# Head mixing with the projection's input turned one group ahead and four row buffers; router logits in column strips

### Which function is being tuned?

```python
x = x + mamba(ln(x)); x = x + ffn(ln(x)); x = x + attn(ln(x)); x = x + ffn(ln(x)); x = x + lin(ln(x))
x = x + moe(ln(x)); x = x + mix(ln(x)); x = x + moe(ln(x))

def moe(x):                                   # E = 8 experts, 2 chosen
    scores = sigmoid(x @ gate_w); sfc = scores + gate_bias
    # the best two of four pairs of experts, then the best two experts among these
    w = 2.5 * top2(sfc) / sum(top2(sfc))
    return sum_k w_k * expert_k(x) + (silu(x @ sw_gate) * (x @ sw_up)) @ sw_down

def mix(x):                                   # per token: 16 heads of 16
    xn = layer_norm(x, ln1_w, ln1_b)
    q, k, v = xn @ q_w.T + q_b, xn @ k_w.T + k_b, xn @ v_w.T + v_b
    q, k = elu(q) + 1, elu(k) + 1
    kv = einsum('bhnd,bhne->bnde', k, v)      # summed over the heads of a token
    attn = einsum('bhnd,bnde->bhne', q, kv) / einsum('bhnd,bnd->bhn', q, k.sum(heads))
    x = x + attn @ o_w.T + o_b
    return x + gelu(layer_norm(x, ln2_w, ln2_b) @ fc_w.T + fc_b) @ proj_w.T + proj_b
```

### What was edited?

Head mixing, projection: two `xT` buffers; group g + 1 is transposed and copied out before group g is projected; VectorE takes moments of group g + 2, takes out group g, normalises group g + 2, then applies the elu of group g. Four row buffers in place of two; SyncE loads the first four halves (the first two groups) within the projection, after the store of the third group. Mixture of experts, both times: the router's weights are padded to 32 columns and made stationary, so that four groups' logits go to four strips of 32 PSUM partitions, are copied out, and are transposed back; half of each group's tiles are normalised on ScalarE.

```diff
 def mix_project(c, z, scr, stored, rows, cleared):
+        xT = s.sb("xT2", [P, 2, KD, GN])
+        EARLY = SLOTS_M * HALF * SET // GN
 # sync
+                for g in range(EARLY + 1):
+                    store(g)
+                sp.wait_ge(stored, 16 * EARLY)
+                sp.wait_ge(cleared, 3)
+                for n in range(SLOTS_M):
+                    load_half(sp, scr, rows, n, n)
+                with sp.Fori(EARLY + 1, G) as g:
+                    store(g)
 # tensor
+                def group(g, slot, first=False, ahead=2):
+                    if ahead >= 1:
+                        norm.transposes(pe, g + 1)
+                    project(g, slot, first)
-                with pe.Fori(1, G) as g:
-                    norm.transposes(pe, g)
-                    project(g)
+                walk(pe, group)
 # scalar
-                with act.Fori(1, G) as g:
-                    norm.copy_out(act, g, qkv_filled, g * GT)
-                    exps(g)
+                def group(g, slot, first=False, ahead=2):
+                    if ahead >= 1:
+                        copy_out(g + 1, 1 - slot, early=first)
+                    exps(g, first)
 # vector
-                    norm.moments(dve, g + 1)
-                    norm.normalise(dve, g + 1, z_tiles(g + 1))
-                    take(g)
-                    elu(g)
+                def group(g, slot, first=False, ahead=2):
+                    if ahead >= 2:
+                        norm.moments(dve, g + 2)
+                    take(g, first)
+                    if ahead >= 2:
+                        norm.normalise(dve, g + 2, z_tiles(g + 2))
+                    elu(g)

+def load_half(sp, scr, rows, n, slot):
+    qk, v, mask, mask_loaded, loaded = rows
+    src = scr[bass.ds(n * HALF * SET, HALF * SET), :].rearrange("(a t) (h e) -> (t h) a e", t=SET, e=HEADW)
+    sp.dma_start(qk[:, slot, 0:HALF * STRIP].rearrange("p (a e) -> p a e", e=STRIP), src[:, :, 0:2 * MD]).then_inc(loaded[slot], 16)
+    sp.dma_start(v[:, slot, :, 0:MD], src[:, :, 2 * MD:HEADW]).then_inc(loaded[slot], 16)

 def mix_heads(...):
-                    if not first:
-                        sp.wait_ge(ov_filled, n * 2 - 2)
+                def load(n, slot):
+                    sp.wait_ge(ov_filled, (n - SLOTS_M) * 2 + 2)
+                    load_half(sp, scr, rows, n, slot)
-                load(0, 0, first=True)
-                load(1, 1, first=True)
                 load_finish_weights(c, sp, fw)
-                with sp.Fori(0, NHALF // 2 - 1) as m:
-                    for slot in range(2):
-                        load(m * 2 + slot + 2, slot)
-                        store(m * 2 + slot, slot)
+                with sp.Fori(0, NHALF // SLOTS_M - 1) as m:
+                    for slot in range(SLOTS_M):
+                        load(m * SLOTS_M + slot + SLOTS_M, slot)
+                        store(m * SLOTS_M + slot, slot)

 def stage_moe(c, name, out=None):
-                    def logits(g):
-                        pe.wait_ge(xT_ready, g * KD + KD)
-                        for j in range(GT):
-                            t = g * GT + j
-                            for k in range(KD):
-                                mm = pe.matmul(lgp[:, 0, t * E:(t + 1) * E], xT_at(k, t * P, P), wr[:, k, :],
+                    def logits(n):
+                        pe.wait_ge(xT_ready, (n + 1) * STRIPS * KD)
+                        for k in range(KD):
+                            for i in range(STRIPS):
+                                mm = pe.matmul(logp[n][i * EW:(i + 1) * EW, :], wr[:, k, :], xT_at(k, (n * STRIPS + i) * GN, GN),
+                    def logits_back(n):
+                        pe.wait_ge(logT_ready, n + 1)
                         for j in range(GT):
+                            mm = pe.transpose(back[n][:, j, :, :].rearrange("p i e -> p (i e)"), logT[:, n, j * P:(j + 1) * P], c.ident[:, :])
                     for g in range(1, G):
                         transposes(g)
-                        logits(g - 1)
-                    logits(G - 1)
+                        if g == STRIPS:
+                            logits(0)
+                        if g == STRIPS + 1:
+                            logits_back(0)
+                    logits(1)
+                    logits_back(1)
 # scalar
+                    def normalise(g):
+                        act.wait_ge(shift_ready, g + 1)
+                        for t in range(g * GT + GT // 2, (g + 1) * GT):
+                            act.activation(xr[:, t, 0:D], c.x_tile(t), ACT.Identity, bias=shift[:, t:t + 1],
+                                           scale=rstd[:, t:t + 1]).then_inc(xa_ready, 1)
+                    normalise(0)
                     for g in range(G):
+                        if g < G - 1:
+                            normalise(g + 1)
                         copy_out(g)
+                        if g == STRIPS:
+                            copy_logits(0)
+                    copy_logits(1)
+                    scores(0)
+                    scores(1)
```

More of the change, by code:

```diff
@@ L1679 @@
 ROUTED_SCALE = 2.5
+EW = 32
+STRIPS = P // EW
 TOP_K = 2
@@ L1743, in stage_moe @@
         rstd = s.sb("rstd", [P, TILES])
+        shift = s.sb("shift", [P, TILES])
+        minus = s.sb("minus", [P, TILES])
+        less = s.sb("less", [P, GT])
         half = s.sb("minus_half", [P, GT])
@@ L1747, in stage_moe @@
         xT = s.sb("xT", [P, KD * T])
+        logT = s.sb("logT", [P, G // STRIPS, GN])
         score = s.sb("score", [P, TILES, E])
@@ L1804, in stage_moe @@
             units = hp, trp
+            logp = tuple(t[:, :, :].rearrange("p i n -> p (i n)") for t in (lgp, rcp))
+            back = tuple(yp[:, 2 * n:2 * n + 2, :].rearrange("p a n -> p (a n)").rearrange("p (j i e) -> p j i e", j=GT, e=EW)
+                         for n in range(G // STRIPS))
             xgp, gup = (trp[:, i, 0:KD * P] for i in range(2)), (hp[:, i, 0:2 * P] for i in range(2))
@@ L1838, in _ @@
                     pool.memset(eps[:, :], EPS).then_inc(half_ready, 1)
-                    pool.wait_ge(half_ready, 2)
+                    pool.memset(less[:, :], -1.0).then_inc(half_ready, 1)
+                    pool.wait_ge(half_ready, 3)
                     for g in range(G):
@@ L1843, in _ @@
                         pool.tensor_tensor(ve[:, at], mv[:, at, 1], eps[:, :], ALU.add).then_inc(eps_added, 1)
-                        pool.wait_ge(eps_added, g + 1)
+                        pool.tensor_tensor(minus[:, at], mv[:, at, 0], less[:, :], ALU.mult).then_inc(eps_added, 1)
+                        pool.wait_ge(eps_added, 2 * g + 2)
                         pool.tensor_tensor(rstd[:, at], ve[:, at], half[:, :], ALU.pow).then_inc(rstd_ready, 1)
+                        pool.wait_ge(rstd_ready, g + 1)
+                        pool.tensor_tensor(shift[:, at], minus[:, at], rstd[:, at], ALU.mult).then_inc(shift_ready, 1)
                     pool.wait_ge(m["xd_padded"], 32)
-                    pool.wait_ge(xn_ready, TILES)
+                    pool.wait_ge(xn_ready, TILES // 2)
+                    pool.wait_ge(xa_ready, TILES // 2)
                     pool.wait_ge(w_loaded, 16 * MOE_LOADS)
@@ L1869, in transposes @@
                     def transposes(g):
-                        pe.wait_ge(xn_ready, g * GT + GT)
+                        pe.wait_ge(xn_ready, (g + 1) * GT // 2)
+                        pe.wait_ge(xa_ready, (g + 1) * GT // 2)
                         if g > 0:
@@ L2003, in silu, with copy_logits, scores @@
                         act.activation(sg[:, n % 2, :], units[n % 2][:, 0, :], ACT.Silu).then_inc(silu_ready, 1)
+                    def normalise(g):
[3 more added lines that the diff above has]
+                                           scale=rstd[:, t:t + 1]).then_inc(xa_ready, 1)
+                    def copy_logits(n):
+                        act.wait_ge(logT_filled, n + 1)
+                        act.copy(logT[:, n, :], logp[n]).then_inc(logT_ready, 1)
+                    def scores(n):
+                        act.wait_ge(logits_ready, n + 1)
+                        for j in range(GT):
+                            last = act.activation(score[:, n * STRIPS * GT:(n + 1) * STRIPS * GT, :].rearrange("p (i j) e -> p i j e", j=GT)[:, :, j, :],
+                                                  back[n][:, j, :, 0:E], ACT.Sigmoid)
+                        last.then_inc(score_ready, 1)
+                    normalise(0)
                     for g in range(G):
+                        if g < G - 1:
+                            normalise(g + 1)
                         copy_out(g)
-                    act.wait_ge(logits_ready, G)
-                    act.activation(score[:, :, :].rearrange("p t e -> p (t e)"), lgp[:, 0, :], ACT.Sigmoid).then_inc(score_ready, 1)
+                        if g == STRIPS:
[3 more added lines that the diff above has]
+                    scores(1)
                     for n in range(UNITS):
```

(117 more changed lines are left out.)

34 lines of the change are left out of this document (15 added, 19 removed).

### Where does the old version spend its time?

The page is one execution under the profiler, slowest core; times in us unless marked ns, Lnnn a source line. Parts: engine busy times, 40 slices in busy tenths (PEclk is TensorE's granted clock), DMA queues, the critical chain, the costliest instruction groups (busy, mean ns, idle before and its releaser), DMA issues. The chain is left out here.

```text
span 4144.2 us, 56135 instructions
## 1 busy us (share of the span) xinstructions
PE 3342.0 (81%) x16616; PEld 1942.9 (47%) x16617; DVE 2685.3 (65%) x5161; ACT 1659.4 (40%) x3197; POOL 1367.5 (33%) x1345
## 2 busy tenths in 40 slices
PE   4877788778669889797988899778885676898985
PEld 1333233333236544444444456556563365666664
DVE  2999899898957676574757486785247444223435
ACT  3655555556425346465555564111131122221122
POOL 2777777677710020202010000542651000001453
PEclk9998898889979979899898999887997888899898
DMA  3645455444500000000000000800343376000136
GB/s 91 136 125 122 117 131 126 114 123 134 140 28 1 14 1 2 2 2 2 2 2 2 1 1 7 230 0 18 111 141 123 98 94 78 21 15 0 50 124 203
DMA packets 370267, 283.00 MB, mean 68 GB/s; under 512 B 214027, under 2 KB 290367, under 8 KB 370017
## 3 DMA queue, kind: packets, MB, share of 16 engines
q1 hardware_dynamic: 356960, 246.40, 24.6%
q0 software_dynamic: 13056, 33.65, 2.4%
HBM read 205.66 MB, written 76.16 MB: 68 GB/s over the span
## 5 line engine op out<-in xcount | busy, mean ns | idle before, releaser
L375 PE MATMUL mamba_banks<-mamba_hc,ident 128*128 128x512 f32 x1024 | 558.8, 669 | 217.2 <-DVE mamba_hc L595 153.6
L425 POOL TENSOR_TENSOR mamba_dBu<-mamba_du,mamba_bcs 128x512 f32<-128x512 f32 x512 | 642.0, 1269 | 271.0 <-DMA mamba_bcs<-mamba_bc 217.4
L548 ACT ACTIVATE mamba_banks<-mamba_delta,mamba_a_neg 128x512 f32<-128x512 f32 x512 | 352.3, 691 | 242.2 <-DVE mamba_hc L595 233.2
L375 PEld LDWEIGHTS mamba_banks<-mamba_hc,ident 128*128 128x128 f32 x1024 | 196.1, 209 | 540.1 <-DVE mamba_hc L595 306.8
L1400 DVE TENSOR_REDUCE attn_mp<-attn_banks 128x1 f32<-128x512 f32 (+3 forms) x768 | 381.9, 550 | 96.9 <-PE attn_banks L1123 54.1
L588 DVE TENSOR_TENSOR_SCAN mamba_banks<-mamba_banks,mamba_dBu 128x512 f32<-128x512 f32 x256 | 311.9, 1219 | 92.6 <-POOL mamba_dBu L425 57.5
L595 DVE TENSOR_TENSOR mamba_hc<-mamba_banks,mamba_bcs 128x512 f32<-128x512 f32 x512 | 343.3, 672 | 17.4 <-PE mamba_banks L375 17.4
L588 DVE TENSOR_TENSOR_SCAN mamba_banks<-mamba_banks,mamba_h_end,mamba_dBu 128x512 f32<-128x512 f32 x256 | 326.8, 1277 | 28.3 <-ACT mamba_banks L548 19.8
L1120 PE MATMUL attn_banks<-attn_kT,attn_qT 96*128 96x512 bf16 (+3 forms) x768 | 274.5, 374 | 9.9 <-ACT attn_kT L1289 5.0
L1136 PE MATMUL attn_banks<-attn_qT,attn_kT 98*128 98x512 bf16 (+3 forms) x768 | 248.7, 339 | 10.2 <-ACT attn_probs L1308 5.3
L1308 ACT ACTIVATE attn_probs<-attn_banks 128x512 f32<-128x512 f32 (+1 forms) x384 | 182.0, 528 | 180.5 <-PE attn_banks L1139 156.0
(11 more groups left out here) (362 smaller groups left out, 6712.5 us busy)
## 6 DMA issues: line engine op xcount, KB each, us to landing
mamba_bcs<-mamba_bc SPq DMA_DIRECT2D x256, 512.0 KB, 5.0
moe_slots_moe<-moe_pad SPq DMA_DIRECT2D x2, 9252.0 KB, 56.1
moe_xg<-moe_slots_moe SPq DMA_DIRECT2D x144, 128.5 KB, 2.1
mix_qkv<-mixA_qkv SPq DMA_DIRECT2D x8, 1536.0 KB, 5.4
moe_xT<-moe_rows SPq DMA_DIRECT2D x16, 512.0 KB, 8.0
moe_rows<-moe_rows SPq DMA_DIRECT2D x16, 512.0 KB, 8.1
mix_qk<-mix_qkv SPq DMA_DIRECT2D x16, 512.0 KB, 4.3
mix_v<-mix_qkv SPq DMA_DIRECT2D x16, 256.0 KB, 6.1
```

The source lines that it names most:

```text
L375: pe.matmul(banks[:, SUMS + k % PAIR, :], c.ident[:, :], hc[:, n % RING, :], start=(st == 0), stop=True, skip_group_check=True).then_inc(s ...
L425: pool.tensor_tensor(dBu[:, n % RING, :], du[:, v, k, :], bcs[:, i_of(n) % 4, 0, :], ALU.mult)\
L548: act.activation(banks[:, n % RING, :], delta[:, v, k, :], ACT.Exp, scale=a_neg[:, k, st:st + 1])\
```

### How long did it take before?

| | before |
| --- | --- |
| time, median of 3 runs | 4148.9 us (4144.11 to 4149.94) |
| the profiled execution's own time | 4146.02 us |
| its span | 4144.2 us |
| TensorE busy (weight loads) | 3342.0 us, 81% (1942.9 us) |
| VectorE, ScalarE, GpSimd busy | 2685.3, 1659.4, 1367.5 us |
| mean granted TensorE clock | 0.891 |
| moe1, mix, moe2 (about, from the timeline) | 2800 to 3133, 3134 to 3816, 3817 to the end |

### Did it help?

Faster: a run takes 1.5% less time than it did.

The changed kernel took 4086.36 us (median of four runs, 4084.28 to 4091.31), the kernel before 4149.42 us beside it (4144.11 to 4155.29): a ratio of 0.985, 95% interval 0.9834 to 0.9865, or 63 us less.

A forecast was written before the change was run, and what follows sets the result against it. Prediction: TensorE bounds the front of the mixture of experts, row loads the heads. Router -14, heads -34, their start -8, projection +8, early loads +5 sum to -43 us: 4106 us, range 4080 to 4131.

The forecast's parts named there:

- The heads: Head mixing, waits for row loads between rounds: with four buffers most of some 42 us goes, counted as -34 us.
- The start of the heads: Before the heads' first round: the first four halves are already there, -8 us.
- The projection: Head mixing's projection: a loss, +8 us as waits for stores show before `take`, +5 us from early loads.
- The early loads ahead of a store: Projection: the early row loads sit before the fourth group's store on the same queue, +5 us.
- The router: Both mixture-of-experts stages: logits in strips about 5 us, groups at 3.2 us instead of 5.0; -14 us for both.
- The rival, that throughput limits the row transfers: Heads' waits stay, early loads hold the projection's stores 30 us: 4172 us; chance of slower by over 0.2% 0.04.

### Why was the prediction right, and where its terms were off?

The prediction, 4106 us (43 less) with a range of 4080 to 4131, was right in direction, and the measured 4086 us (63 less) lie in the range. Two of its terms were wrong by 32 and 14 us, in opposite directions; that the sum came within 20 us is in part luck.

**The main cause.** The time fell because the heads, the stretch that multiplies each token's heads, no longer wait for their rows: it took 145.4 us in place of 211.3. Its rows come in sixteen halves of 256 tokens, each loaded into a row buffer. Four such buffers in place of two do this, and not that the first four halves are loaded early, within the projection. With two buffers and all else as changed the heads took 206.3 us, and projection and heads together 386.8 us, against 385.4 us before. With four buffers filled only after the projection the heads took 152.3 us, and the kernel, at 4083.5 us, was as fast as with the whole change.

**The heads, forecast -34 us, measured -66.** The mechanism was right, the size was not. The forecast counted only the waits for rows, 42 us between rounds, and left some 8 us of them standing because the transfers fill much of the queues. Both steps failed. First, nothing was left standing: all 42.4 us went, and the queues, at a DMA share of 0.76 before, took the same rows at 1.09. Second, the waits had a cost that no wait shows. Around 11 of the 14 waits TensorE ran at its 1.2 GHz level for a while: the granted clock in the middle of the heads was 0.84, and it is 1.00 without the waits. With the waits the same instructions took 165.5 us of busy time in the heads, 28 us more than the 137.5 they take now. When TensorE was made to stand still by VectorE instead, with four buffers and no row to wait for, 33.6 us of added pauses lengthened the heads by 50.0 us, at a clock of 0.89. The Trainium skill, page "TensorE: Matmul & The Clock Gate", section "HAM oscillation — how this bites in real kernels", describes bursts of matmuls between waits for transfers that each start at the slow level. The trace agrees in part: the four longest of the 14 waits (3.73 to 3.94 us) were followed by bursts that start at the slow level, in seven others it came within the burst, and three bursts ran at the full level.

**The start of the heads, forecast -8 us, measured -8.4.** The first round comes 6.5 us after the projection's end in place of 15.0, since its rows are there; with the rows loaded only after the projection it came after 13.3 us.

**The projection, forecast +13 us (8 for the new order, 5 for the early loads), measured +27.1.** That it would lose was right. In `take` VectorE writes a group's projection to the buffer whose last store must have landed. Before, normalising the next group covered that landing; with normalisation moved behind `take`, the wait shows in every group but the first (3.8 us in a usual one) and a group takes 19.1 us in place of 17.5. That is 1.6 us a group, where 1.9 were forecast for five groups (which makes 9.5, not the 8 of the sum). With the old order put back alone the projection took 171.3 us in place of 186.2 and the kernel 4066.5 us, so the order costs 14.9 us. Two things were put at nothing. The first group is projected only after the second has been turned, so it waits for the second's whole normalisation: its last step, the elu, ended 45.6 us into the stage in place of 35.2, and 37.6 us in with the old order. The order thus cost 8.0 us there and some 7 us over the other groups. And twice as many buffers are twice as much to clear, which delays VectorE (below): 2.4 us of that start with the old order, and nearly 4 us with the new one (with two buffers and all else as changed it ended 41.9 us in, in place of 45.6).

**The early loads ahead of a store, forecast +5 us, measured +8.8** (the projection took 177.4 us with the loads moved behind it). `take` of the fifth group waited 9.88 us in place of 3.8, since the store it waits for is queued behind the loads, as forecast, and behind that pause TensorE's tiles came later too: VectorE waited 4.3 us for the third tile where it is 2.1 us in other groups.

**The router, forecast -14 us, measured -17.4** (-8.0 and -9.4). The pace of the groups was as forecast, 3.2 us in place of 5.0. The logits took 7.2 us a stage where about 5 were forecast, from instructions that had run at a mixture of both clock levels; these ran at a granted clock of 0.50. (The 512 matmuls of that forecast stand in the trace as 1024 instructions, two each, so its 0.08 us is the time of two.) Even so the front of moe2 ended 10.6 us earlier, 36.9 us into the stage in place of 47.5, where 7 were forecast; which of the smaller terms was too dear was not measured apart. The times agree: with the old router put back alone the kernel's ratio to before went from 0.985 to 0.989.

**The rival, that throughput limits the row transfers** and the heads' waits stay, is refuted: with all sixteen halves loaded after the projection, the heads took 152.3 us against 211.3, with no wait for rows between rounds.

### What carries over to other kernels?

Where TensorE waits for transfers between short bursts, price a wait at more than its length: read the granted clock of that stretch, and count what the busy time would be at the full level. Here 42 us of waits went with 28 us of busy time. Give a load lead by buffers before giving it an earlier place, and look at what the earlier place pushes back on the same queue. Before moving work behind a wait, ask what it was covering; here the old order of the projection, with the new buffers, early loads and router, was the fastest of all, 4066.5 us.

### What did the runs show of the hardware?

While GpSimd cleared the row buffers in SBUF, VectorE's normalisations, which read and write SBUF, stood still. Four of them that take 1.13 us elsewhere took 7.88 us in the changed kernel, from the start of GpSimd's clears to just after the end of the second. Timeline of VectorE and GpSimd:

```profile
3145.92 3.56 POOL L2364 MEMSET mix_qk<- 128x4160 f32 x1
3146.00 7.88 DVE L196 TENSOR_SCALAR mixA_xn<-mix_z,mixA_rstd_z 128x256 f32<-128x256 f32 x4 [0.58 <-POOL mixA_rstd_z L183]
3149.42 3.65 POOL L2365 MEMSET mix_v<- 128x4096 f32 x1
```

In the kernel before, the clears were half as long (1.83 and 1.80 us) and the same normalisations took 4.44 us:

```profile
3151.29 1.83 POOL L2287 MEMSET mix_qk<- 128x2080 f32 x1
3151.37 4.44 DVE L196 TENSOR_SCALAR mixA_xn<-mix_z,mixA_rstd_z 128x256 f32<-128x256 f32 x4 [0.57 <-POOL mixA_rstd_z L183]
3153.06 1.80 POOL L2288 MEMSET mix_v<- 128x2048 f32 x1
```

The Trainium skill, page "SBUF — State Buffer", section "Who interferes with whom", says that GpSimd and VectorE share a pair of SBUF ports, which VectorE's `tensor_scalar` can use in its two-port modes, and that the instruction issued first then holds the pair alone to its end. The trace agrees with such a wait, though it does not show the ports or the mode: the normalisations took 3.44 us longer where the clears did by 3.58 us (3.56 + 3.65 against 1.83 + 1.80).

The other surprise is that pauses this short lower TensorE's clock: with four buffers, pauses of about 2.8 us once per half brought the granted clock in the middle of the heads from 1.00 to 0.89. Ten of 15 such pauses were followed by the 1.2 GHz level, five were not, and the runs do not show what decides.
